# TensorE's order in a slice stage: logits and turn of later tiles in front of the sums of the tile behind

### What does this kernel compute?

```python
x = x + gnn(layernorm(x), adj, ...)
x = x + ffn(layernorm(x)[None], ...)[0]

# inside ffn: H, P, G = 8, 64, 64; x is 1 x 8192 x 256
fx = (x @ W_fx.T + b_fx).reshape(B, N, H, P).transpose(0, 2, 1, 3)
xm = (x @ W_x.T + b_x).reshape(B, N, H, P).transpose(0, 2, 1, 3)
sw = softmax((xm @ W_slice.T + b_slice) / temp, axis=-1)
snorm = sw.sum(2)
st = einsum('bhnc,bhng->bhgc', fx, sw) / (snorm + 1e-05)[..., None]
ot = hydra(st.transpose(0, 2, 1, 3).reshape(B, G, 512), ...)
out = einsum('bhgc,bhng->bhnc', ot, sw)      # then out @ out_w.T + out_b
```

### What was edited?

In the loop over the 64 tiles, TensorE's order was: sums of the tile behind, logits two tiles ahead, turn three tiles ahead, extras. It becomes: logits, turn, sums, extras. No operation is added or removed, every wait stays with its operation, and the loops of the other engines stay as they are. The three extra tiles behind the loop keep their order.

```diff
@@ -1348,12 +1348,12 @@
                     for j in range(2):
                         logits(j)
                     for tile in range(NT):
-                        if tile > 0:
-                            sums(tile - 1)
                         if tile + 2 < NT:
                             logits(tile + 2)
                         if tile + 3 < NT:
                             turn(tile + 3)
+                        if tile > 0:
+                            sums(tile - 1)
                         extras(tile)
                     sums(NT - 1)
                     for tile in range(NT, X_END):
```

### What does the profiler show before the change?

One profiled execution on the slowest core, in us unless ns is written; L12 is line 12 of the kernel. 1 busy time (PEld: TensorE's weight loads), 2 busy tenths in 40 slices (PEclk: granted clock), 3 DMA queues, 4 the chain that ended last, 5 costly groups with the idle time before them and its releaser, 6 DMA issues. The chain is left out here.

```text
span 1939.9 us, 24801 instructions
## 1 busy us (share of the span) xinstructions
PE 1708.0 (88%) x5994; PEld 1038.1 (54%) x5994; DVE 1598.5 (82%) x4485; ACT 1252.0 (65%) x1715; POOL 1192.7 (61%) x1015
## 2 busy tenths in 40 slices
PE   7996899999999999999999999648877878763998
PEld 6883455555555555555555555434333534432786
DVE  5664899999999999999999999868999999525121
ACT  2337988888888888888888888317766565321000
POOL 2333787787787877787888787742264746600620
PEclk9998999999999999999999999869999999866899
DMA  6676889898888889888989889323332411130475
GB/s 194 197 266 235 330 337 352 344 347 333 341 332 342 341 342 350 343 343 335 344 330 344 337 344 349 89 89 143 117 127 80 150 47 63 45 131 1 138 212 172
DMA packets 137275, 468.13 MB, mean 241 GB/s; under 512 B 26296, under 2 KB 87903, under 8 KB 128630
## 3 DMA queue, kind: packets, MB, share of 16 engines
q1 hardware_dynamic: 88450, 361.11, 48.9%
q0 software_dynamic: 38256, 96.42, 15.3%
q10 hardware_dynamic: 10448, 9.26, 1.4%
HBM read 436.57 MB, written 52.04 MB: 252 GB/s over the span
## 5 line engine op out<-in xcount | busy, mean ns | idle before, releaser
L714 POOL DMA_INDIRECT near<-node_table,column x640 | 794.4, 1241 | 210.3 <-issue 189.2
L616 PE MATMUL p_f<-adj,fold_diag 128*128 128x512 f32 x1024 | 487.2, 610 | 9.6 <-PEq L322 9.4
L680 ACT ACTIVATE seen<-adj 128x8192 bf16<-128x8192 f32 x64 | 450.0, 7031 | 39.3 <-DMA adj<-in_adj 28.3
L685 ACT ACTIVATE seen<-adj 128x8192 bf16<-128x8192 f32 x64 | 449.0, 7015 | 0.1
L629 PE MATMUL p_o<-near,ident 128*128 128x256 f32 x1280 | 296.2, 387 | 0.0
L616 PEld LDWEIGHTS p_f<-adj,fold_diag 128*128 128x128 f32 x1024 | 186.5, 193 | 199.4 <-issue 189.0
L629 PEld LDWEIGHTS p_o<-near,ident 128*128 128x128 f32 x1280 | 242.0, 193 | 31.2
L616 PE MATMUL p_f<-half,fold_diag 128*128 128x512 f32 x512 | 234.4, 600 | 0.0
L1258 ACT ACTIVATE ex<-logit,top 128x64 f32<-128x64 f32 x536 | 178.6, 336 | 20.2 <-DVE top L1185 19.8
L1424 POOL TENSOR_TENSOR slice_sum<-slice_sum,sw 128x512 f32<-128x512 f32 x66 | 85.2, 1290 | 171.9 <-DVE sw L1195 171.7
L552 DVE TENSOR_TENSOR near<-near,w 128x1280 f32<-128x1280 f32 x128 | 190.4, 1488 | 0.1
(11 more groups left out here) (311 smaller groups left out, 2877.6 us busy)
## 6 DMA issues: line engine op xcount, KB each, us to landing
adj<-in_adj SPq DMA_DIRECT2D x64, 4096.0 KB, 14.6
slice_weights_t<-sw_t SPq DMA_DIRECT2D x67, 256.0 KB, 2.0
big<-slice_weights_t SPq DMA_DIRECT2D x67, 256.0 KB, 3.0
near<-node_table,column POOLq DMA_INDIRECT x640
node_table<-row_out SPq DMA_DIRECT2D x64, 132.0 KB, 3.1
resid<-residual_rows SPq DMA_DIRECT2D x64, 132.0 KB, 2.9
x_rows<-resid SPq DMA_DIRECT2D x64, 128.0 KB, 1.7
x<-x_rows SPq DMA_DIRECT2D x8, 1024.0 KB, 5.6
```

The lines of the kernel that those rows point to most:

```text
L616: mm = pe.matmul(p_f[u][:, at], fold_diag[:, g * P:(g + 1) * P], src, start=j == 0, stop=j == FOLDS - PAIRS - 1)
L680: nc.scalar.activation(seen[:], adj[:, u, :], ACT.Sign, accum_out=count[:, tile:tile + 1]).then_inc(counted, 1)
L685: nc.scalar.activation(seen[:], adj[:, u, :], ACT.Abs, accum_out=total[:, tile:tile + 1]).then_inc(counted, 1)
L714: pool.indirect_dma_start(out=near[:, n * SLOTS + k, :], out_offset=None, in_=node_table, in_offset=bass.IndirectOffsetOnAxis(ap=by, axis= ...
```

### What were the times without the change?

| | before |
|---|---|
| time, median of 3 runs | 1944.82 us (1943.23 to 1948.71) |
| profiled execution: its time, its span | 1941.73 us, 1939.9 us |
| TensorE busy over the span | 88% |
| VectorE busy over the span | 82% |
| ScalarE busy over the span | 65% |
| GpSimd busy over the span | 61% |
| in the slice stage, 1350 to 1400 us: VectorE, TensorE, ScalarE, GpSimd busy | 47.97, 41.09, 35.54, 13.71 us |
| granted TensorE clock there, share of full speed | 1.00 |
| in the slice stage, 1500 to 1550 us: VectorE, TensorE, ScalarE, GpSimd busy | 45.22, 42.42, 27.56, 36.85 us |
| granted TensorE clock there | 0.93 |

### What happened to the run time?

The edit hardly moved the run time (-0.27%).

| | before | after |
|---|---|---|
| time, median of 20 runs each, side by side | 1943.93 us | 1938.46 us (1932.77 to 1943.74) |
| ratio, 95% interval | | 0.9973 [0.9960, 0.9986] |
| profiled execution: its time, its span | 1941.73, 1939.9 us | 1936.55, 1934.8 us |
| slice stage, 1350 to 1400 us: VectorE, TensorE, ScalarE, GpSimd busy | 47.97, 41.09, 35.54, 13.71 us | 48.56, 42.27, 37.35, 13.56 us |
| slice stage, 1500 to 1550 us: VectorE, TensorE, ScalarE, GpSimd busy | 45.22, 42.42, 27.56, 36.85 us | 47.90, 43.92, 29.75, 37.57 us |

The kernel is about 5 us faster: the interval leaves 2.7 to 7.8 us of 1944 us.

The account below looks back on a forecast made before the run. VectorE, busy about 48 of 50 us, was taken to set the slice stage's pace. Shorter waits for roots (3 us likely) and exponentials (some 2 us) sum to about 5 us, giving 1940 us, between 1933 and 1947.

Parts of the forecast that it names:

- ScalarE is free about 1.1 us earlier per tile; most tiles gain nothing from it.: Slice stage: ScalarE's two copies end near 1394.9 us against 1396.1; VectorE's own work fills most tiles, so only its waits shrink.
- Seven waits for the roots give 3 us.: VectorE's seven waits for ScalarE's square roots, about 0.7 us each, would shrink: 5 us at most, 3 likely.
- Some 2 us of waits for exponentials.: VectorE's waits for ScalarE's exponentials at the head and in the last tiles would shrink by some 2 us.
- The way to a slower time: the turn's wait for the normalised rows holds up the sums, and with them ScalarE.: Turn's wait, ahead of the sums, delays ScalarE's weights copy and next exponentials: 0.7 us in a dozen light tiles, 1953 us; chance of slower 0.14.

### Why was the prediction right?

The forecast was 1940 us, 5 us faster, within 1933 to 1947 us. The time was 1938.46 us, 0.9973 [0.9960, 0.9986] of before. The mechanism, an earlier turn that frees ScalarE and so shortens VectorE's waits, was right; that its two terms came to the measured sum was partly luck. Below, "the loop" is the time from VectorE's first bias addition to its last weights of tile 63, and a numbered tile the time from its bias addition to the next one's.

**The main cause.** VectorE sets the pace of the slice stage, and its own waits are what another engine's order can remove. It waited for exponentials because ScalarE began them late, and ScalarE was late because in its queue the copy of the turned rows stood in front, waiting for a turn that TensorE did last. Tile 23 of the kernel before shows it in the timeline (start, duration, engine, operation, idle before it):

```profile
1424.47 0.17 DVE L1185 TENSOR_SCALAR top<-top 128x8 f32<-128x8 f32 x1
...
1427.19 0.37 ACT L1250 COPY b_xn_t<-b_p_t 128x256 f32<-128x256 f32 x1 [1.97 <-PE b_p_t L1307]
...
1427.46 0.35 ACT L1258 ACTIVATE ex<-logit,top 128x64 f32<-128x64 f32 x1
...
1430.25 0.20 DVE L1192 RECIPROCAL top<-top 128x8 f32<-128x8 f32 x1 [0.95 <-ACT ex L1258]
```

The maxima were done at 1424.6 us; the exponentials began at 1427.46, after a copy that had waited 1.97 us for the turn; and VectorE, in its next round, waited 0.95 us for them. With the change the same tile reads:

```profile
1426.83 0.17 DVE L1185 TENSOR_SCALAR top<-top 128x8 f32<-128x8 f32 x1
...
1427.59 0.38 ACT L1250 COPY b_xn_t<-b_p_t 128x256 f32<-128x256 f32 x1
1427.86 0.36 ACT L1258 ACTIVATE ex<-logit,top 128x64 f32<-128x64 f32 x1
...
1431.57 0.20 DVE L1192 RECIPROCAL top<-top 128x8 f32<-128x8 f32 x1
```

The copy has no wait, the exponentials begin 0.9 us behind the maxima and not 2.8, and VectorE doesn't wait. Over the loop of 64 tiles ScalarE's wait for the turn was 96.2 us before and has no line after (its waits for the transposed weights, with no line before, are 39.7 us); VectorE's waits for exponentials and roots went from 18.0 and 17.6 us (two profiles of before) to 11.2 and 14.6 (two of the change).

That this wait can carry the gain without the earlier logits is shown by leaving TensorE's order alone and letting ScalarE copy the turned rows one round later: the loop went from 365.3 and 363.9 us (two profiles of before) to 358.0, the kernel took 0.9975 [0.9956, 0.9994] of before, and VectorE's waits for ScalarE fell to 7.2 us. With the turn alone ahead of the logits, which end no earlier, it took 0.9958 [0.9937, 0.9979]. With the logits alone in front it took 0.9971 [0.9951, 0.9992]: there too the turn came earlier, since TensorE's round starts at the maxima instead of the weights, and ScalarE's longest wait for it fell from 3.7 to 1.5 us. In the change itself two thirds of what VectorE's waits lost, 4.9 of 7.4 us, were waits for ScalarE and 2.5 us waits for TensorE.

**TensorE's clock has a part in it.** The granted clock of the loop was 0.96 in both profiles of before, 0.98 and 0.97 with the change, 0.97 to 0.99 in the other four variants. Tile 8 shows what that does in the order of before. TensorE had waited 2.01 us for the weights; then its clock fell to the lower of its two levels (1.2 and not 2.4 GHz), the product of the sums took 3.38 us instead of 1.88, the turn behind it was late, and VectorE waited 1.22 us for the exponentials:

```profile
1333.00:1336.50 3.50, 3.50 (x8) 1.81 (x7) 3.40 (x8) 2.56 (x15) 1.17 (x1) 0.51 0.25 90
```

```profile
1333.46 3.38 PE L1326 MATMUL p<-sw,b_xn 128*128 128x512 f32 x4
...
1338.81 0.37 ACT L1250 COPY b_xn_t<-b_p_t 128x256 f32<-128x256 f32 x1 [3.25 <-PE b_p_t L1307]
...
1341.87 0.20 DVE L1192 RECIPROCAL top<-top 128x8 f32<-128x8 f32 x1 [1.22 <-ACT ex L1258]
```

(The first line is a stretch: its length, busy us and instructions of PE, PEld, DVE, ACT and POOL, granted clock, DMA share, GB/s.) The lost 1.5 us are more than the wait, so by this estimate the order of before would have had no wait in tile 8 at full clock. Both profiles of before have this lower clock there, no profile of the change or of the four variants has it in tiles 6 to 8, so the 1.3 us that tile 8 gains are not the order's alone. Tile 32 is of the same kind (the product of the sums took 3.35 us, VectorE waited 0.51 us). Most of the gain is not of this kind. In tiles 3, 4, 29, 46 and 59 to 62 no profile of before or of the change has a lowered clock in the tile or the three ahead of it, and together they went from 39.9 us in both profiles of before to 35.35 and 35.38: 4.5 us. Whether the order also brings about that the clock falls less often stays open.

The queue effect has a sentence in the Trainium skill, "PSUM — Partial Sum Buffer", section "Engine vs sequencer instructions": the queues of ScalarE, VectorE and GpSimd are strictly first in, first out. The trace agrees: with its maxima ready, ScalarE held back the exponentials for 1.97 us and more behind a copy that had to wait.

**Step by step.**

- *ScalarE is free about 1.1 us earlier per tile; most tiles gain nothing from it.* Right (the forecast's own end times, 1396.1 and 1394.9, give 1.2). In the tile used for the forecast it was 1.4 us (5.53 against 4.13 us behind the start of the weights). In tiles 9 to 20 every tile took the same as before within 0.1 us.
- *Seven waits for the roots give 3 us.* This term failed. (The four waits that it was read from, 3.3 us, are 0.8 us each and not 0.7.) There were six such waits in the loop, 5.2 and 5.4 us before and 3.8 and 5.0 us with the change, 0.9 us less on the average, and that gave no time. The three waits of tiles 13, 37 and 45 (1.7 and 1.6 us before) fell to 0.3 us, and yet these tiles took 6.12, 8.06 and 5.15 us before and after, within 0.01 us. Behind the root VectorE copies the result, which takes 0.17 us elsewhere; here the copy stood until 0.03 us after GpSimd's addition, whenever it began. Tile 13, before and then after (GpSimd's addition of before ended at 1371.72 us):

```profile
1370.82 0.20 DVE L222 RECIPROCAL root_var<-root_var 128x8 f32<-128x8 f32 x1 [0.45 <-ACT root_var L217]
1371.17 0.58 DVE L225 COPY rstd<-root_var 128x8 f32<-128x8 f32 x1
```

```profile
1372.16 1.27 POOL L1424 TENSOR_TENSOR slice_sum<-slice_sum,sw 128x512 f32<-128x512 f32 x1 [4.72 <-DVE sw L1195]
1372.34 1.12 DVE L225 COPY rstd<-root_var 128x8 f32<-128x8 f32 x1
```

  Of the other three, the one of tile 29 fell from 1.42 to 0.29 us and its tile from 7.24 to 6.12, but those of tiles 5 and 21 grew, from 1.38 and 0.73 us to 1.63 and 1.58 (in the second profiles from 1.38 and 1.00 to 3.25 and 1.12). There ScalarE's copy of the weights stands in front of the root, and it waited for the store of earlier weights, 2.89 and 3.55 us against 1.70 and 2.69 before (second profiles: 3.62 and 3.08, 1.65 and 2.96). Why these stores hold it longer with the change stays open.
- *Some 2 us of waits for exponentials.* Undersized: 12.8 and 12.2 us before, 7.4 and 9.6 us with the change, 4.0 us on the average. Single waits of 0.5 to 1.2 us at tiles 3, 8 and 32 vanished in both profiles, the one at 24 (0.95 us) in one of them; in tiles 8 and 32 the clock had its part, as said. The stretches that were read for the forecast did not add them up over the loop.
- *What the sum left out on the gaining side.* VectorE also waited for TensorE itself: for the sums of the repaired rows (4.3 and 3.2 us before, 1.9 and 2.0 us after) and for late logits (0.7 us before, none after). 2.5 us on the average, and the place of the logits has to do with it: with the turn, but not the logits, ahead these waits were 9.7 us, with the logits alone in front 1.7. A wait of 2.0 us for the repaired rows' sums stood in the same 200 us from which the forecast took its waits.
- *What it left out on the losing side.* VectorE's waits in the loop fell by 7.4 us (22.3 to 14.9 on the average), the loop by 5.3 us (364.6 to 359.3). The 2.1 us between them lie where VectorE ran into GpSimd. In tiles 13, 37 and 45, as said, 1.4 and 1.3 us less of waiting gave nothing. In tiles 61 and 62 the waits for exponentials fell by 1.5 us and the tiles by 0.6: the negation of the maxima took 0.17 us in each before, and 0.55 and 0.87 us after, when it ended 0.04 us behind GpSimd's addition. Behind the loop another 1.3 us came back: from the last weights to the extra tiles' first logits it took 37.5 and 36.9 us before and 38.6 and 38.4 us after. There VectorE waits for gathered rows, 6.10 us before and 8.57 us after: it comes to that instruction earlier and waits longer. The rows are gathered by GpSimd, which in the last tiles of the loop does an addition of 1.28 us and two gathers of 1.0 us or more in each tile; before, it still waited for VectorE's weights there (1.45 us the longest), and after it had no such wait. That it is GpSimd which can't follow a faster VectorE is read from that, and not tested.

- *The way to a slower time: the turn's wait for the normalised rows holds up the sums, and with them ScalarE.* Not seen as a loss in the middle of the loop. With the turn in front of everything, sums behind it and logits last, the kernel still took 0.9967 [0.9948, 0.9986] of before, and its waits for TensorE (13.0 us) lay nearly all in the last tiles.

The sum came out right by luck: the 3 us of the roots gave nothing, the 2 us of the exponentials were 4.0 us, of which 0.9 were lost again in tiles 61 and 62; and neither the 2.5 us of waits for TensorE nor the 1.3 us that came back behind the loop were in it. The net of the averages is 5.3 - 1.3 = 4.0 us; the timed difference is 5.5 us (1943.93 - 1938.46), and its interval holds both.

**What stays open.** Whether the change is better or worse than the other four ways of releasing ScalarE: their intervals overlap throughout. Whether the change costs something in the first six tiles (25.1 and 27.5 us against 25.5 twice): the longer of them had a mean granted clock of 0.66 from 1325 to 1330 us, right behind an idle time of TensorE. And how much of the gain would be left at an unchanged clock, beyond the 4.5 us above.

### What carries over to other kernels?

Where one engine is busy for 95% of a stage, list that engine's own waits over the whole stage, not over a sample of it: they bound what a reordering elsewhere can give through them (22 us here, of which 7 went and 5 showed in the loop). Then look at what stands right behind each wait: where the next instruction stands for another engine anyway, as VectorE's copy did for GpSimd's addition, the wait is worth nothing. Then follow each wait one engine further back: the engine that is late (ScalarE) may itself be held at the head of its queue by something that nobody needs yet (the copy of rows for three tiles ahead), and moving that producer forward or that copy back measured alike. Here 1.3 us of what the loop gained came back behind it.

### What did the runs show of the hardware?

A small VectorE instruction can stand for as long as a GpSimd instruction beside it. At the start of the stage, in the timeline of before:

```profile
1275.73 12.20 POOL L1374 MEMSET big<- 128x14528 f32 x1 [17.35 <-POOLq L571]
...
1276.16 11.82 DVE L1062 TENSOR_SCALAR exc<-off 128x64 f32<-128x64 f32 x1
```

Its neighbours of the same 128x64 size took 0.22 to 0.23 us; this one ended at 1287.98 us, 0.05 us after GpSimd's memset (1287.93). The Trainium skill, "SBUF — State Buffer", section "SBUF: two separate sides", says that VectorE and GpSimd share a pair of ports under an exclusive lock, which is held for a whole instruction when VectorE works in one of its two-port modes. The trace agrees in the 11.82 us. This one lies ahead of the loop and takes the same before and after, so it has no part in the result; VectorE's copies behind the roots in tiles 13, 37 and 45 do: they took up to 1.12 us instead of 0.17 and ended 0.03 us after GpSimd's addition.
